# Compressed output behind the probabilities times V of step 1, VectorE's compressed chain behind the scores, V's second half built by GpSimd

**Profile.** The page is one execution under the profiler, slowest core; times in us unless marked ns, Lnnn a source line. Parts: engine busy times, 40 slices in busy tenths (PEclk is TensorE's granted clock), DMA queues, the critical chain, the costliest instruction groups (busy, mean ns, idle before and its releaser), DMA issues.

```text
span 611.0 us, 18936 instructions
## 1 busy us (share of the span) xinstructions
PE 571.5 (94%) x7718; PEld 448.1 (73%) x7718; DVE 435.0 (71%) x1310; ACT 308.5 (50%) x860; POOL 298.3 (49%) x291
## 2 busy tenths in 40 slices
PE   5688999999999999999999999999999999999966
PEld 4476777778787777777787878787777777777744
DVE  6766758485868677685868585868677685858664
ACT  1437736454655546373645554645446373646443
POOL 6580007374554647373637374554647373635222
PEclk9698999999999999999999999999999999999979
DMA  8900039170707152432516080707052433400002
GB/s 293 344 5 1 2 114 425 42 311 4 310 4 274 41 206 107 149 166 83 230 39 277 2 312 3 311 4 287 27 226 89 169 145 113 202 11 1 3 2 69
DMA packets 19670, 82.50 MB, mean 135 GB/s; under 512 B 4736, under 2 KB 8960, under 8 KB 11008
## 3 DMA queue, kind: packets, MB, share of 16 engines
q1 hardware_dynamic: 19584, 81.29, 34.2%
HBM read 80.24 MB, written 1.05 MB: 133 GB/s over the span
## 4 chain that ended last, share of the span: by engine, by line
PE 69%; DVE 20%; issue 6%; ACT 3%; DMA 1%; DVEq 0%; SPq 0%; ACTq 0%
PE bank L450 10%; PE bank L527 10%; PE bank L556 10%; PE bank L573 10%; PE bank L437 8%; PE bank L547 7%; DVE s_neg L980 4%; PE bank L429 3%; DVE c_g L1051 2%; PE bank L564 2%; PE bank L612 2%; ACT pc_T L679 1%; PE bank L594 1%; DVE c_p L1054 1%; DVE c_p L1055 1%
## 5 line engine op out<-in xcount | busy, mean ns | idle before, releaser
L385 POOL TENSOR_TENSOR prob<-prob,rloc 128x512 f32<-128x512 f32 (+1 forms) x128 | 125.2, 987 | 279.2 <-DVE rloc L1015 275.9
L752 ACT ACTIVATE prob<-s_neg,ncol 128x256 f32<-128x256 f32 (+1 forms) x256 | 123.7, 485 | 92.6 <-DVE ncol L980 92.5
L768 ACT COPY turned_o<-bank 128x512 f32<-128x512 f32 (+1 forms) x128 | 64.3, 553 | 62.6 <-PE bank L547 62.6
L980 DVE CUSTOM_DVE_ANT_0 s_neg<-bank,mask_l 128x256 f32<-128x256 f32 (+1 forms) x256 | 89.0, 402 | 8.9 <-PE bank L527 7.7
L437 PE MATMUL bank<-xr_h,pw_h 128*128 128x512 f32 x192 | 79.0, 412 | 5.6 <-DVE xr_l L894 4.0
L1020 DVE TENSOR_TENSOR acc<-acc,bank 128x512 f32<-128x512 f32 x64 | 43.0, 686 | 50.2 <-PE bank L573 50.2
L437 PE MATMUL bank<-xr_l,pw_h 128*128 128x512 f32 x192 | 75.9, 395 | 0.0
L437 PE MATMUL bank<-xr_h,pw_l 128*128 128x512 f32 x192 | 75.6, 394 | 0.0
L450 PE MATMUL bank<-conv_w,kvb 128*32 128x64 f32 x4096 | 70.4, 220 | 0.0
L450 PEld LDWEIGHTS bank<-conv_w,kvb 128*32 128x32 f32 x4096 | 60.2, 110 | 13.2 <-issue 13.1
L547 PE MATMUL bank<-ident,prob 128*128 128x128 f32 x480 | 64.9, 276 | 0.1
(11 more groups left out here) (156 smaller groups left out, 971.3 us busy)
## 6 DMA issues: line engine op xcount, KB each, us to landing
conv_w<-in_conv_dram SPq DMA_DIRECT2D x64, 1024.0 KB, 9.4
proj_w<-in_proj_dram SPq DMA_DIRECT2D x16, 384.0 KB, 3.6
raw<-in_w_dram SPq DMA_DIRECT2D x2, 1024.0 KB, 11.1
out_w<-in_L_attn_w_out_dram SPq DMA_DIRECT2D x16, 128.0 KB, 2.1
acc<-in_L_attn_inp_dram SPq DMA_DIRECT2D x4, 256.0 KB, 3.6
pos_T<-in_pos_dram SPq DMA_DIRECT2D x1, 1024.0 KB, 8.0
out_dram<-acc SPq DMA_DIRECT2D x4, 256.0 KB, 2.2
conv_b<-in_bias_dram SPq DMA_DIRECT2D x16, 16.0 KB, 12.2
```

Source lines behind the costliest of these rows:

```text
L385: pool.tensor_tensor(out=prob[:, b % 4, :, lo:], in0=prob[:, b % 4, :, lo:], in1=rloc[:, b].unsqueeze(2).broadcast_to([P, 2, 2 * W - lo]), ...
L752: act.activation(prob[:, b % 4, h, lo:], s_neg[:, b % 2, h, lo:], ACT.Exp, bias=ncol[:, b, h:h + 1], scale=-1.0, accum_out=lsum[:, b, h:h ...
L768: act.copy(prob_T[:, b % 2, which], src[:, which]).then_inc(pt_evac, 1)
L980: ins = dve.tensor_tensor_reduce(out=s_neg[:, b % 2, h, c0 * W:].rearrange("p (c j) -> p c j", j=W), in0=p_sim[h][:, (b % 2) * 256 + c0 * ...
```

**Starting point.**

| | before |
|---|---|
| median of 3 | 611.83 us (611.75 to 613.37) |
| profiled execution | 612.79 us, span 611.0 us |
| PE busy | 571.5 us (94%) |
| DVE (VectorE) busy | 435.0 us (71%) |
| ACT (ScalarE) busy | 308.5 us (50%) |
| POOL (GpSimd) busy | 298.3 us (49%) |
| chain that ended last | PE 69%, DVE 20%, issue 6%, ACT 3%, DMA 1% |
| TensorE's granted clock | 0.98 of full speed |

**Computes.**

```python
kb = (k + tile(k_pos)).reshape(b, H, nc, CBS, DH)        # CBS = 64, nc = 16
vb = (v + tile(v_pos)).reshape(b, H, nc, CBS, DH)
ck = einsum('bhnti,hoit->bhno', kb, kc_w) + kc_b
cv = einsum('bhnti,hoit->bhno', vb, vc_w) + vc_b
cattn = softmax(where(cmask, -max, einsum('bhid,bhjd->bhij', q, ck) * SCALE))
comp = einsum('bhij,bhjd->bhid', cattn, cv)
local = local_attention(q, k, v)                         # W = 128
out = (cw[..., 0:1] + cw[..., 1:2]) * local + cw[..., 2:3] * comp
return out.transpose(0, 2, 1, 3).reshape(b, n, H * DH) @ w_out
```

**Change tried.** On TensorE the turned compressed probabilities (items c0, c1) come behind the turning of the local probabilities of step 1, where they came behind that of step 0; items t0, t1 come ahead of them. The first compressed output product no longer opens the bank ahead of everything; it comes behind the products of step 1 and closes it, and block 0 opens it. VectorE takes scores 2 and 3 and the scale factors of rows 2 and 3 ahead of most of the compressed chain. The second half of V's tiles for the convolution is built by GpSimd from the copy of V, where VectorE built it. ScalarE's copy of c0 comes behind the turned blocks 2 and 3.

```diff
+            def build_v1(q):
+                for h in range(2):
+                    r = slice(64 * h, 64 * h + 64)
+                    pos = pos_T[r, q, 1].unsqueeze(2).broadcast_to([64, CBS, NB // 2])
+                    c = 32 + 16 * h + NB // 2
+                    pool.tensor_tensor(out=kvb[r, :, c:c + NB // 2], in0=v_T[r, 512:1024].rearrange("p (n t) -> p t n", t=CBS),
+                                       in1=pos, op=ALU.add).then_inc(bdv_ready, 1)
+                pool.wait_ge(bdv_ready, q * 2)
...
                     build(pr.p + 1, pr.nxt, 1)
+                    pool.wait_ge(emptied[1], pr.ordinal("v1"))
+                    build_v1(pr.p + 1)
                 scale(2)
                 scale(3)
...
                 turn_probs(0)
+                if prep:
+                    (t0, t1)
+                sims(p, s, 2)
+                pv(0)
+                if prep:
+                    conv(nx, 0, 16)
+                turn_probs(1)
                 pe.wait_ge(pc_ready, p + 1)
                 for half in range(2):
                     item(f"c{half}", f)
-                comp_out(0)
-                if prep:
-                    (t0, t1)
-                sims(p, s, 2)
-                pv(0)
-                if prep:
-                    conv(nx, 0, 16)
-                turn_probs(1)
                 sims(p, s, 3)
                 if prep:
                     conv(nx, 16, 32)
                 pv(1)
+                comp_out(0)
                 turn_probs(2)
...
ScalarE
                 turned(0)
                 turned(1)
-                evac("c0")
                 if prep:
                     evac("t0")
                 exps(p, 4)
                 exps(p, 5)
                 turned(2)
                 turned(3)
+                evac("c0")
...
VectorE
                 dve.wait_ge(csim_read, p + 1)
                 cs2 = c_s[:].rearrange("p b h n -> p (b h) n")
+                scores(p, 2)
+                scores(p, 3)
                 (c_m)
                 (c_s = c_s - c_m).then_inc(cs_ready, 1)
-                scores(p, 2)
-                scores(p, 3)
+                row_scale(2)
+                row_scale(3)
                 dve.wait_ge(ce_ready, p + 1)
                 (c_l, c_r, c_g, c_f, c_p).then_inc(pc_ready, 1)
-                row_scale(2)
-                row_scale(3)
-                evac("c1")
-                if prep:
-                    build_half("v1")
+                if prep:
+                    evac("t1")
                 scores(p, 4)
                 scores(p, 5)
-                if prep:
-                    evac("t1")
                 row_scale(4)
                 row_scale(5)
+                evac("c1")
                 scores(p, 6)
                 scores(p, 7)
```

More of the change, by code:

```diff
@@ L47 @@
 RING0 = len(ORDER)
-PAIR_ITEMS = ["k0", "k1", "v0", "v1", "q0", "q1", "c0", "c1", "t0", "t1", "y0", "y1", "y2", "y3"]
+PAIR_ITEMS = ["k0", "k1", "v0", "v1", "q0", "q1", "t0", "t1", "c0", "c1", "y0", "y1", "y2", "y3"]
 LAST_ITEMS = ["c0", "c1", "y0", "y1", "y2", "y3"]
@@ L189, in layer @@
         pv_done, o_evac = sem("pv_done"), sem("o_evac")
+        comp_done, bdv_ready = sem("comp_done"), sem("bdv_ready")
         step_begun, split_begun = sem("step_begun"), sem("split_begun")
@@ L551, in pv @@
                 def pv(step):
+                    if step == 0:
+                        pe.wait_ge(o_evac, p * 2 + FREE_BANK)
                     for b in (2 * step, 2 * step + 1):
                         pe.wait_ge(pt_evac, p * T + (b + 1 + FREE_BANK))
-                        for c in range(0 if b else 1, 2):
+                        first = 0 if b else 1
+                        for c in range(first, 2):
                             for h in range(2):
@@ L557, in pv @@
                                                  v_tok[s][:, b - 1 + c, 64 * h:64 * h + 64], prob_T[:, b % 2, 2 * h + c, :],
-                                                 start=False, stop=True, skip_group_check=True)
+                                                 start=(b == 0), stop=True, skip_group_check=True)
                         last.then_inc(pv_done, 1)
@@ L562, in comp_out @@
                     pe.wait_ge(emptied[half], pr.ordinal(f"c{half}", PAIR_ITEMS if prep else LAST_ITEMS))
-                    pe.wait_ge(o_evac, p * 2 + (half + FREE_BANK))
-                    pe.matmul(p_o[:], cv_bd[:], pc_T[:, half * 512:half * 512 + 512], start=True, stop=False,
-                              skip_group_check=True)
+                    if half:
+                        pe.wait_ge(o_evac, p * 2 + (1 + FREE_BANK))
+                    pe.matmul(p_o[:], cv_bd[:], pc_T[:, half * 512:half * 512 + 512], start=(half == 1), stop=(half == 0),
+                              skip_group_check=True).then_inc(comp_done, 1)
                 def y(j):
@@ L607, in pair @@
                 turn_probs(0)
+                if prep:
+                    for half in range(2):
+                        pe.wait_ge(emptied[half], pr.ordinal(f"v{half}"))
+                        item(f"t{half}", v_back(half))
+                sims(p, s, 2)
+                pv(0)
+                if prep:
+                    pe.wait_ge(bd_ready, p * 4 + 8)
+                    pe.wait_ge(bd2_ready, p * 2 + 6)
+                    pe.wait_ge(bdv_ready, p * 2 + 2)
+                    pe.wait_ge(conv_in[nx], (pr.nxt_use + 1) * 64)
+                    pe.wait_ge(csim_read, p + 1)
+                    conv(nx, 0, 16)
+                turn_probs(1)
                 pe.wait_ge(pc_ready, p + 1)
@@ L615, in pair @@
                     item(f"c{half}", f)
-                comp_out(0)
-                if prep:
-                    for half in range(2):
-                        pe.wait_ge(emptied[half], pr.ordinal(f"v{half}"))
-                        item(f"t{half}", v_back(half))
-                sims(p, s, 2)
-                pv(0)
-                if prep:
[L624 to L627, removed]
-                    conv(nx, 0, 16)
-                turn_probs(1)
                 sims(p, s, 3)
@@ L773, in second_half @@
                     if name == "k1":
-                        act.wait_ge(bd2_ready, p * 4 + 6)
+                        act.wait_ge(bd2_ready, p * 2 + 6)
                         last = act.copy(k_T[pr.nxt][:, 512:1024], ring[1][:])
@@ L995, in link_c, with build_k1 @@
                     dve.wait_ge(cchain, p * CCHAIN + c[0])
[L997 to L1003, removed]
+                def build_k1():
+                    dve.wait_ge(filled[1], pr.ordinal("k1"))
+                    build(p + 1, 0, ring[1])
                 def evac(name):
@@ L1022, in o_out @@
                 def o_out(half):
+                    dve.wait_ge(comp_done, p * 2 + 1)
                     dve.wait_ge(pv_done, p * T + (4 * half + 4 + FREE_PV))
@@ L1036, in pair @@
                 if prep:
-                    build_half("k1")
+                    build_k1()
                 dve.wait_ge(csim_done, p + 1)
```

**Effect.** The kernel now needs 1.8% more time.

The changed kernel is slower. Its median is 623.74 us (622.64 to 625.11, 4 runs); the kernel before, on the same chip, took 612.6 us (611.75 to 613.48). The ratio is 1.0179, with a 95% interval of 1.0151 to 1.0208. The profiled execution has a span of 620.9 us against 611.0, 9.9 us more.

A forecast was written before the change was run, and what follows sets the result against it. TensorE, busy 94% of the span, was taken to bound the kernel. Per pair +0.9 + 0.25 - 0.53 = +0.6 us, +9 us over 15 pairs, less about 2 in the last: 619 us, range 604 to 630.

The forecast's parts named there:

- The subtraction meets GpSimd: VectorE's subtraction of the compressed maximum, now behind scores 2 and 3, waits for GpSimd's addition, ending near 326.95 instead of 325.06.
- q1 waits for its ring bank: TensorE's fourth projection, q1, needs the bank that ScalarE's later copy of V's second half frees; it slips about 0.9 us.
- the second t item: On TensorE, the second turned half of V waits some 0.25 us more per pair for q1's copy.
- the two idle times: TensorE's idling on the compressed output, 0.30 us for c_p and 0.23 us for ScalarE's copy, goes: 0.53 us per pair.
- The last pair: The final head pair, which has no such projections for TensorE to wait at, gives back about 2 us.
- The other side: Subtraction unhindered, V's copy slips only 0.4 us, q1 hardly waits, 0.53 us per pair gained: 604 us; chance of faster 0.27.

**Why the prediction was right, and where its sum was not.**

**Main cause.** The change is slower because of VectorE's new order: scores 2 and 3 ahead of the compressed subtraction, and the scale factors of rows 2 and 3 ahead of the compressed chain. With that order alone put back, and all else of the change kept, the kernel took 607.34 us, 0.9899 of the kernel before, where the changed kernel took 1.0179. Putting back only the subtraction, ahead of scores 2 and 3, gave 610.99 us. The rival, that GpSimd's 2.8 us of additional building per pair are the cost, falls as the main cause: with the building alone put back on VectorE, right behind the subtraction, the kernel still took 618.97 us, and the fastest of all kernels here (607.34 us) has the building on GpSimd. In the new order the building costs 0.8% (1.0179 against 1.0097).

**The direction and the size held.** The forecast was 619 us in a range of 604 to 630; 623.74 us were measured. That it came so near is in part luck: a term left out and a gain sized too small, both told below, cancel in part, and the first pair became 1.2 us shorter where the forecast had 0.6 us more for every pair.

**The subtraction meets GpSimd: right.** The forecast was that VectorE's operations with two inputs in SBUF wait for GpSimd's running one, that the subtraction would come at 2.3 us behind c_s just behind the begin of GpSimd's addition of V, and end 1.9 us later than before. It came at 2.48 us, took 1.29 us, and ended 3.77 us behind c_s against 1.96: 1.8 us later. With GpSimd held back until it was done it took 0.425 us in all 16 pairs. The Trainium skill, "SBUF — State Buffer", section "Who interferes with whom", states the same rule: a VectorE instruction with two SBUF inputs contends with a GpSimd instruction that reads SBUF, and the loser waits for the whole of the other. The trace agrees (0.425 against 1.292 us). The Trainium skill says in the same section that a reduction never contends on this chip, and the trace agrees there too: c_l took 0.41 us with GpSimd adding beside it and 0.42 us with GpSimd idle.

**q1 waits for its ring bank: right in the trace.** The forecast was about 0.9 us, and 0.25 us for the second t item. In the pair read, q1's first product begins 0.83 us later than the 0.23 us spacing of the products ahead of it would have it, and the second t item 0.44 us later than the 0.11 us spacing of the products of the first.

**But this wait does not set the time.** The sum took it as the term that decides. With ScalarE's copy of V ahead of c_e the wait of q1 was gone, the t item waited 0.75 us for q1's copy instead of 0.27, and the kernel took 623.82 us; with GpSimd held back until the subtraction was done it was gone too and the kernel took 624.87 us. A second path of the same length lies beside it and was not followed: the exponentials of rows 2 and 3, the scale factors, the compressed chain, scores 4 and 5, TensorE's third scores of the pair (its products for blocks 6 and 7). That is the step that failed: the sum stopped at t1, and left out that the compressed chain, once behind the scale factors, carries scores 4 and 5 with it. It showed as 0.44 us more in the pair (0.36 us of them as TensorE's idle time for scores), and as 0.73 us where the first wait had been taken away. With the subtraction put back ahead of scores 2 and 3 it still stood at 0.73 us per pair; with the scale factors put back behind the compressed chain as well it was gone.

**What the change removes was sized too small.** The forecast took the two idle times, 0.53 us. Counted from when TensorE could have issued, the turning of c_p began 0.46 us late and the compressed output 0.34 us, 0.80 us together. So these terms of a pair come to 0.83 + 0.44 + 0.44 - 0.80 = 0.91 us, against the forecast's 0.6; the median pair took 0.95 us more (33.62 against 32.67), and the mean of all 15 rose by 0.79 alone because the first became shorter. The last pair gave back 0.8 us, not 2.

**The other side.** The forecast's strongest way to a faster kernel, 604 us, was that the subtraction gets in without waiting. In the kernel with GpSimd held back it did, and that took 624.87 us, since GpSimd's work then ended later and VectorE's chain met it there. So it was not enough in that kernel; what it would do with GpSimd on time is not shown. With the subtraction ahead of scores 2 and 3 the kernel took 610.99 us although the subtraction itself took 1.05 us, as in the kernel before: what counted was VectorE's order.

**What stays open.** The 0.34 us per pair that TensorE waits for GpSimd's scaled row 3 in the fastest kernel could perhaps be had as well, with the scale factors in the middle of the chain; it wasn't tried. Nor was the second edit alone, the scale factors behind the chain with the subtraction still behind the scores, so how the 2.8% divide between the two parts of the order is known only for the first (2.2%, then 0.6% more; the intervals of the two kernels, 0.9937 to 0.9982 and 0.9861 to 0.9937, just touch, and the median pair took 32.74 and 32.45 us). Which of the parts that stayed, TensorE's order, ScalarE's or GpSimd's building, gives the fastest kernel its 1.0% was not taken apart.

**What to carry to other kernels.**

When a chain of small operations is moved behind others on an in-order engine, follow it to all that stands behind it on that engine, not only to the first wait that it makes: here the first wait could be taken away twice at no gain, since a second path ended at the same place. Taking an idle time away from the bounding engine (0.8 us per pair here) needed no new order on VectorE: with VectorE's order left alone the kernel was 1% faster than before. Look at the usual pair apart from the first and the last, too: it gained only 0.2 us of the 0.8 (32.67 to 32.45 us), in part because of a new wait of 0.34 us for GpSimd's scaled row. Place operations with two SBUF inputs, and casts within SBUF, where GpSimd pauses: a cast of 0.43 us became one of up to 1.47 us.

**What the runs showed of the hardware.**

- A tiny operation pays the same wait as a large one. The scale factor of a row, 128x2 elements, took 0.16 us alone and 0.98 us behind GpSimd's addition of 1.4 us; c_g, 128x16, took 0.18 us at its shortest and 0.98 us in most pairs before. Such waits are counted as busy time of VectorE, so its busy share hides them.
- The wait ends with GpSimd's running instruction and not with its series: VectorE got in between two additions (the subtraction ended at 330.21, 0.29 us after the first of them, with the second recorded to 331.4). So an operation that comes half a microsecond sooner may end at the very same time, and that is what cancelled the gain of the earlier copy of V (the scale factor of row 3 began 6.90 us behind c_s instead of 7.38 and ended 7.88 us behind it instead of 7.87).
- A cast from SBUF to SBUF waits as well, though it has only one input: the cast of c_p (128x512) took 0.43 us in the kernel before and 1.47 us against GpSimd's additions where VectorE's old order stood in the changed kernel.
- It works both ways: where VectorE built V's second half beside GpSimd's building of the first, GpSimd's two additions took 3.54 us instead of 2.8 and VectorE's two took 3.13 us, where they took 2.22 us with GpSimd adding for less of the time.
